# Three-layer compressed interaction network on one core: aligned buffers, whole four-tile units for cast and subtraction, and another order of work on every engine

## The chip, the cores and the metric

The kernel runs on one core of one Trainium2 chip. The metric is the device time of one execution in microseconds (us), as the median of repeated executions. A difference within 0.2% (about 4 us here) counts as no change.

## What is computed

```python
# x: (2048, 32, 32) f32; W0: (128, 32*32); W1: (128, 64*32); W2: (1, 64*32)
h = x; directs = []
for i, (W, b) in enumerate(zip((W0, W1, W2), (b0, b1, b2))):
    O, H = W.shape[0], h.shape[1]
    z = einsum('bhd,bmd,ohm->bod', h, x, W.reshape(O, H, 32))
    z = relu(z + b[None, :, None])
    if i < 2: h, direct = z[:, :O//2, :], z[:, O//2:, :]
    else:     direct = z
    directs.append(direct)
return sum(concatenate(directs, axis=1), axis=-1)      # (2048, 129)
```

Every layer multiplies each feature of `h` with each feature of `x`, element by element, and contracts the products with the weights. Layer 1 (64 features of `h`, 32 of `x`, 128 outputs) is most of the work.

## The kernel before

**Tiling.** The 2048x32 pairs (b, d) are the columns. They are cut into 128 chunks of 512 columns. A chunk `c` is `k = c mod 4` of its group `i`; 4 chunks share the buffers `xlo` and `direct`. Partitions hold the products of pairs of features, 128 at a time: one such block of 128x512 is called a tile.

**Layer 1** has 16 tiles per chunk, in eight units. P and R have four tiles each, Q and S two, A, B, C, D one. P, Q, A, B use the first copy of h (`ha`), R, S, C, D the spread one (`hb`); both lie in PSUM. A tile of P, Q, R or S is made so: VectorE multiplies (`mult`, L626, result `prod1` in SBUF, the whole unit in one instruction); ScalarE casts to fp32r (`cast`, L478, `prodh`), GpSimd subtracts the cast from the product (`low`, L341, `prodl`), both two tiles at a time. A tile of A to D goes another way: `mult_dp` (L635, into the one PSUM tile `dp`), `cast_dp` (L484) on ScalarE, `low_dp` (L640) on VectorE. Then TensorE runs `unit` (L416), three matmuls per tile with 512 columns each: high weights with `prodh`, high weights with `prodl`, low weights with `prodh`; 48 per chunk, all accumulated in one bank `z1[k % 2]`.

`prod1`, `prodh` and `prodl` have one buffer per tile, so for each unit of the next chunk the multiplication waits for the subtraction (`s_lo`) and the cast waits for TensorE's use (`s_used`). `dp` is one tile for all four of A to D, so each of their multiplications waits for the subtraction of the unit before.

**Layer 0** of chunk c+2 runs in TensorE's step c (`layer0`, L404, L406, L407: eight f32 matmuls and two fp32r ones); its products come from one VectorE instruction of 128x2048 (L620), out of `xps`, the PSUM copy of x (`copy_x`, L471). `out0` (L490) writes its result to `direct`; `copy_ha` (L497) and, after the queue of SyncE (SP) has spread the rows over the partitions by DMA (`spread_hb`, L227), `copy_hb` (L504) put h into PSUM. `out1` (L518, L519) reads the finished bank of layer 1.

**Layer 2** runs once in four chunks: `layer2_u` (L425) on TensorE, `layer2` (L646) on VectorE, `layer2_sum` (L430), `out2` (L523), `reduce2` (L652). Once in four chunks GpSimd also makes the pairs of layer 0, `product16` and `low16`, with `round16` on ScalarE between them.

**Order.** All engines run written-out programs, four chunks to a loop body, and wait on semaphores. What an engine does within a chunk is exactly the order of calls in its `step`. TensorE before: Q C B [sum] A P, layer 0, R S [u] D.

**Addresses.** Tensors lie one behind the other in each partition. `prod1flat` has 6240 words, so the tensors behind it (`prodh`, `prodl`, `direct`, `hbs`, `h2`, `v`) start 384 bytes past a multiple of 512; `z2s` and `z2c` (64 bytes each) bring `sums` and the weights back to a multiple of 512.

Of the kernel before, what the change touches and what calls it, by code (L numbers as in the profile page):

```python
# [5 lines left out]
F32 = mybir.dt.float32  # L6
# [10 lines left out]
def cin_kernel(nc, r_x, W0, b0, W1, b1, W2, b2, out):  # L17
# [22 lines left out]
    COUNT = {"P": 4, "R": 4, "Q": 2, "S": 2, "A": 1, "B": 1, "C": 1, "D": 1}  # L40
    TILE0 = {"P": 4, "R": 4, "Q": 2, "S": 2, "A": 0, "B": 1, "C": 0, "D": 1}
    SIDE = {"P": 0, "R": 1, "Q": 0, "S": 1, "A": 0, "B": 0, "C": 1, "D": 1}
    LOWS = {"P": 2, "R": 2, "Q": 1, "S": 1, "A": 1, "B": 1, "C": 1, "D": 1}
    NPROD = 12

    def tiles(n):
        return slice(FIRST[n], FIRST[n] + COUNT[n])

    def part(n, j):
        return slice(FIRST[n] + 2 * j, FIRST[n] + 2 * j + 2)  # L50

    with ExitStack() as ctx:  # L52
        def sb(name, shape, dtype=F32):
# [15 lines left out]
        prod16 = sb("prod16", [P, C])  # L69
        prod16r = sb("prod16r", [P, C], F32R)  # L70
        WDBL = 3 * F * (2 * F + 1)
        prod1flat = sb("prod1", [P, max(NPROD * C, WDBL)])
        prod1 = prod1flat[:, 0:NPROD * C].rearrange("p (t n) -> p t n", n=C)
        prodh = sb("prodh", [P, 2 * NT, C], F32R)
        prodl = sb("prodl", [P, 2 * NT, C], F32R)
# [2 lines left out]
        h2 = sb("h2", [P, 2, C])  # L78
        v = sb("v", [P, C])
        z2 = v[0:BUFS, :]  # L80
        z2s = sb("z2s", [P, CB])
        z2c = sb("z2c", [P, CB])
        sums = sb("sums", [P, B])

        w0raw = h2[:, :, :].rearrange("p a n -> p (a n)")
# [15 lines left out]
        small = sb("biases_and_qsel", [P, 7])  # L101
        b0s, b1s, b2s = (small[:, n:n + 1] for n in range(3))
        ident = sb("ident", [P, P])
        qsel = small[:, 3:7]

        z0 = ps("z0", [P, C])
# [84 lines left out]
        def known(c):  # L191
            return isinstance(c, int)
# [11 lines left out]
        def _(sp):  # L204
# [38 lines left out]
            def step(i, k):  # L243
                c = BUFS * i + k
                if not known(c) or c + 3 < NC:
                    sp.wait_ge(s_xps, c + 3)
                    load_x4(c + 3)
                if not known(c) or c + 1 < NC:
                    spread_hb(c + 1, (k + 1) % BUFS)
                if not known(c) or c + 7 < NC:  # L250
                    sp.wait_ge(s_rows, 16 * (c + 7 - BUFS) + 16)
                    if not known(c) or c + 8 < NC:
                        copy_rows(c + 8, 0, s_rows)
                    sp.wait_ge(s_rep, 16 * c + 48)
                    repeat_rows(c + 7)
                elif c + 7 == NC:
                    sp.wait_ge(s_rep, 16 * (NC - BUFS))
                if not known(c) or c + 2 < NC:
                    sp.wait_ge(s_p1["R"], c + 1)
                    load_hi(c + 2, k)  # L260
                if k == 0 and (not known(i) or i + 1 < NS):
                    sp.wait_ge(s_p16, i + 1)
                    load_pairs(i + 1)
                if k == 2:
                    if not known(i) or i >= 1:
                        sp.wait_ge(s_v, i)
                    load_xq(i)
                if not known(c) or c + BUFS < NC:
                    sp.wait_ge(s_dp, 4 * c + 4)
                    load_lo(c + BUFS, k)  # L270
                if k == 3 and (not known(i) or i >= 1):
                    store_z2(i - 1)
# [45 lines left out]
        def _(pool):  # L318
# [17 lines left out]
                nc.gpsimd.tensor_tensor(prod16r[half, :], prod16[half, :], prod16r[half, :].bitcast(F32),  # L336
                                        ALU.subtract).then_inc(s_l16, 1)

            def low(n, j, c):
                pool.wait_ge(s_hi[n], LOWS[n] * c + j + 1)  # L340
                nc.gpsimd.tensor_tensor(prodl[:, part(n, j), :], prod1[:, part(n, j), :],  # L341
                                        prodh[:, part(n, j), :].bitcast(F32), ALU.subtract).then_inc(s_lo[n], 1)

            def step(i, k):
                c = BUFS * i + k
                pairs = k == 2 and (not known(i) or i + 1 < NS)
                if pairs:
                    product16(i + 1)
                low("P", 0, c)
                low("Q", 0, c)  # L350
                low("P", 1, c)
                if pairs:
                    pool.wait_ge(s_lo["P"], LOWS["P"] * c + 2)
                    low16(i + 1)
                    pool.wait_ge(s_l16, i + 2)
                low("R", 0, c)
                low("R", 1, c)
                low("S", 0, c)

            pool.wait_ge(s_cst, 6)  # L360
            product16(0)
# [14 lines left out]
        def _(pe):  # L376
# [30 lines left out]
                nc.tensor.matmul(z0[:, :], w16l[:, k, :], prod16r[:, :], start=False, stop=True).then_inc(s_z0, 1)  # L407

            def unit(n, c, k, first=False, last=False):
                pe.wait_ge(s_lo[n], LOWS[n] * (c + 1))  # L410
                z = z1[k % 2][:, :]
                for t in range(FIRST[n], FIRST[n] + COUNT[n]):
                    passes = ((w1Th[:, t, :], prodh[:, t, :]), (w1Th[:, t, :], prodl[:, t, :]),
                              (w1Tl[:, t, :], prodh[:, t, :]))
                    for m, (w, p) in enumerate(passes):
                        mm = nc.tensor.matmul(z, w, p, start=first and t == FIRST[n] and m == 0,  # L416
                                              stop=last and t == FIRST[n] + COUNT[n] - 1 and m == len(passes) - 1)
                mm.then_inc(s_used[n], 1)
# [13 lines left out]
            def step(i, k):  # L432
                c = BUFS * i + k
                later = not known(i) or i >= 1
                if not known(c) or c >= 2:
                    pe.wait_ge(s_z1r, c - 1)
                unit("Q", c, k, first=True)
                unit("C", c, k)
                unit("B", c, k)
                if k == 1 and later:  # L440
                    layer2_sum(i - 1)
                unit("A", c, k)
                unit("P", c, k)
                if not known(c) or c + 2 < NC:
                    layer0(c + 2, (k + 2) % BUFS, i + (k + 2) // BUFS)
                unit("R", c, k)
                unit("S", c, k)
                if k == 0 and later:
                    layer2_u(i - 1)
                unit("D", c, k, last=True)  # L450

            layer0(0, 0, 0)
            layer0(1, 1, 0)
# [12 lines left out]
        def _(act):  # L466
# [3 lines left out]
                    act.wait_ge(s_p0, c)  # L470
                nc.scalar.copy(xps[:, :], x4[:, :]).then_inc(s_xps, 1)  # L471

            def cast(n, j, c):
                if j == 0:
                    act.wait_ge(s_p1[n], c + 1)
                    if not known(c) or c >= 1:
                        act.wait_ge(s_used[n], c)
                nc.scalar.copy(prodh[:, part(n, j), :], prod1[:, part(n, j), :]).then_inc(s_hi[n], 1)  # L478

            def cast_dp(n, c):  # L480
                act.wait_ge(s_dp, 4 * c + "ABCD".index(n) + 1)
# [18 lines left out]
            def copy_hb(c):  # L500
                act.wait_ge(s_hbs, 48 * c + 48)
                if not known(c) or c >= 1:
                    act.wait_ge(s_dp, 4 * c)
                nc.scalar.copy(h1[1][:, :], hbs[:, :]).then_inc(s_hb, 1)  # L504

            def round16(g):
# [3 lines left out]
                nc.scalar.copy(prod16r[:, :], prod16[:, :]).then_inc(s_h16, 1)  # L510

            def out1(c, k, g):
                act.wait_ge(s_used["D"], c + 1)
                if not known(g) or g >= 1:
                    act.wait_ge(s_u, g)
                z = z1[k % 2]
# [8 lines left out]
            def step(i, k):  # L525
                c = BUFS * i + k
                cast_dp("A", c)
                if k == 2 and (not known(i) or i >= 1):
                    out2(i - 1)
                cast("P", 0, c)  # L530
                cast("Q", 0, c)
                cast_dp("B", c)
                if not known(c) or c + 2 < NC:
                    copy_x(c + 2)
                if not known(c) or c + 1 < NC:
                    out0(c + 1, (k + 1) % BUFS)
                cast("P", 1, c)
                if k == 2 and (not known(i) or i + 1 < NS):
                    round16(i + 1)
                cast_dp("C", c)  # L540
                cast("R", 0, c)
                cast("S", 0, c)
                cast_dp("D", c)
                if not known(c) or c + 1 < NC:
                    copy_ha(c + 1, (k + 1) % BUFS)
                cast("R", 1, c)
                if not known(c) or c + 1 < NC:
                    copy_hb(c + 1)
                if not known(c) or c >= 1:
                    out1(c - 1, (k - 1) % BUFS, i + (k - 1) // BUFS)  # L550

            for half in range(2):
                act.dma_start(w0raw[H * half:H * half + H, :], W0[H - H * half:O - H * half, :]).then_inc(s_w0, 16)
# [35 lines left out]
        def _(dve):  # L589
# [32 lines left out]

            def mult(n, c, k):
                if not known(c) or c >= 1:
                    dve.wait_ge(s_lo[n], LOWS[n] * c)
                nc.vector.tensor_tensor(prod1[:, tiles(n), :],  # L626
                                        h1[SIDE[n]][:, :].unsqueeze(1).broadcast_to([P, COUNT[n], C]),
                                        x_of(n, k), ALU.mult).then_inc(s_p1[n], 1)
# [32 lines left out]
            def step(i, k):  # L661
# [5 lines left out]
                mult_dp("A", c, k)  # L667
                dve.wait_ge(s_xhi[k % 2], 64 * (BUFS // 2 * i + k // 2 + 1))
                mult("P", c, k)
                mult("Q", c, k)  # L670
                low_dp("A", c)
                mult_dp("B", c, k)
                dve.wait_ge(s_hb, c + 1)
                mult("R", c, k)
                if k == 2 and later:
                    reduce2(i - 1)
                low_dp("B", c)
                mult_dp("C", c, k)
                mult("S", c, k)
                low_dp("C", c)  # L680
                mult_dp("D", c, k)
                if k == 1 and later:
                    layer2(i - 1)
                if not known(c) or c >= 2:
                    reduce(c - 2, (k - 2) % BUFS)
                low_dp("D", c)

            dve.wait_ge(s_trc, 2)
# [42 lines left out]
```

## Time and profile before

| | |
|---|---|
| time, median of 3 | 2071.14 us (2070.71 to 2071.33) |
| profiled execution, its own time | 2071.62 us |
| span of its instructions | 2069.7 us |
| TensorE matmul busy | 2021.9 us, 98% |
| VectorE busy | 1929.7 us, 93% |
| GpSimd busy | 1899.2 us, 92% |
| ScalarE busy | 1653.1 us, 80% |
| mean granted TensorE clock | 0.994 |

The span is the time from the first instruction to the last; the time of the execution is 1.9 us more. In the rows, PE is the matmul side of TensorE, PEld its weight loads, DVE VectorE, ACT ScalarE, POOL GpSimd, SPq the DMA queue of SyncE. L416 is line 416 of the kernel before.

### The profile page before, as it was taken

To read this page: it belongs to the slowest core of one execution; us is meant where nothing else is said; L and a number is where in the kernel's file an instruction comes from. 1 tells how busy PE (TensorE), PEld (TensorE's weight loads), DVE (VectorE), ACT (ScalarE), POOL (GpSimd) and SP (SyncE) were. 2 spreads that over 40 slices of the span, in tenths; PEclk is the share of its full clock that TensorE was granted. 3 is DMA by queue.
4 is the path that set the end of the run, shared out by engine and by line. 5 is a ranking of instruction groups with operands and counts; after the bars stand their busy time and mean duration, and the time that the engine had idled before them with its cause. 6 is when DMAs were issued, how large, how long until landed. Compare 5 with 4: busy or idle time off the path is not lost.

```text
span 2069.7 us, 31929 instructions
## 1 busy us (share of the span) xinstructions
PE 2021.9 (98%) x7656; PEld 1411.7 (68%) x7656; DVE 1929.7 (93%) x1879; ACT 1653.1 (80%) x2250; POOL 1899.2 (92%) x844
## 2 busy tenths in 40 slices
PE   3899999999999999999999999999999999999998
PEld 1676777677777667766767766777776777776675
DVE  4999999999999999999999999999999999999996
ACT  2888888888888888888888888888888888888885
POOL 0999999999999999999999999999999999999996
PEclk9899999999999999999999999999999999999999
DMA  8889878888888888887888788788788888888861
GB/s 202 181 184 201 184 178 195 194 181 196 184 185 187 194 188 188 183 192 185 189 199 185 177 196 189 183 199 184 179 195 193 184 194 183 187 186 193 186 156 34
DMA packets 286063, 380.48 MB, mean 184 GB/s; under 512 B 107552, under 2 KB 107552, under 8 KB 285792
## 3 DMA queue, kind: packets, MB, share of 16 engines
q1 hardware_dynamic: 285136, 378.72, 80.7%
q10 hardware_dynamic: 912, 1.59, 0.2%
q8 instruction: 6, 0.10, 0.0%
q14 instruction: 9, 0.07, 0.0%
HBM read 345.53 MB, written 17.84 MB: 176 GB/s over the span
## 4 chain that ended last, share of the span: by engine, by line
PE 96%; SPq 1%; POOL 1%; DMA 1%; ACT 0%; issue 0%; DVE 0%; POOLq 0%; DVEq 0%; ACTq 0%
PE z L416 69%; PE z L404 21%; PE uz L425 2%; PE uz L430 1%; PE z L407 1%; PE z L406 1%; POOL prodl L341 1%; DMA x_chunks<-in_r_x_dram 1%; SPq L214 0%; SPq L207 0%; SPq L218 0%; DMA hbs<-direct 0%; ACT prodh L478 0%; SPq L233 0%; POOLq L52 0%
## 5 line engine op out<-in xcount | busy, mean ns | idle before, releaser
L341 POOL TENSOR_TENSOR prodl<-prod,prodh 128x1024 fp32r<-128x1024 f32 x768 | 1818.3, 2406 | 126.4 <-ACT prodh L478 124.0
L478 ACT CAST prodh<-prod 128x1024 fp32r<-128x1024 f32 x768 | 800.8, 1047 | 179.8 <-PE z L416 85.9
L416 PE MATMUL z<-prodh,w1Th 128*128 128x512 f32 x2048 | 816.4, 399 | 15.4 <-POOL prodl L341 15.4
L416 PE MATMUL z<-prodh,w1Tl 128*128 128x512 f32 x2048 | 810.0, 396 | 0.0
L416 PE MATMUL z<-prodl,w1Th 128*128 128x512 f32 x2048 | 808.8, 395 | 0.0
L416 PEld LDWEIGHTS z<-prodh,w1Th 128*128 128x128 f32 x2048 | 385.7, 188 | 157.2 <-issue 54.0
L404 PE MATMUL z<-prod,w0T 128*128 128x512 f32 x1024 | 465.0, 597 | 7.4 <-DVE prod L620 6.0
L416 PEld LDWEIGHTS z<-prodh,w1Tl 128*128 128x128 f32 x2048 | 385.4, 188 | 92.1
L416 PEld LDWEIGHTS z<-prodl,w1Th 128*128 128x128 f32 x2048 | 386.0, 188 | 89.5
L640 DVE TENSOR_TENSOR prodl<-dp,prodh 128x512 fp32r<-128x512 f32 x512 | 349.7, 683 | 75.0 <-ACT prodh L484 74.9
L484 ACT CAST prodh<-dp 128x512 fp32r<-128x512 f32 x512 | 299.5, 585 | 132.2 <-DVE dp L635 101.1
L404 PEld LDWEIGHTS z<-prod,w0T 128*128 128x128 f32 x1024 | 195.5, 191 | 206.5 <-issue 193.3
L620 DVE TENSOR_TENSOR prod<-xps,xlo 128x2048 f32<-128x2048 f32 x128 | 292.2, 2283 | 12.2 <-ACT xps L471 10.8
L626 DVE TENSOR_TENSOR prod<-hb,xhi 128x2048 f32<-128x2048 f32 x128 | 291.9, 2280 | 0.0
L626 DVE TENSOR_TENSOR prod<-ha,xhi 128x2048 f32<-128x2048 f32 x128 | 291.8, 2280 | 0.0
L635 DVE TENSOR_TENSOR dp<-hb,xlo 128x512 f32<-128x512 f32 x256 | 179.1, 700 | 8.8
L635 DVE TENSOR_TENSOR dp<-ha,xlo 128x512 f32<-128x512 f32 x256 | 177.8, 695 | 4.9 <-ACT ha L497 0.5
L626 DVE TENSOR_TENSOR prod<-hb,xlo 128x1024 f32<-128x1024 f32 x128 | 155.4, 1214 | 0.0
L626 DVE TENSOR_TENSOR prod<-ha,xlo 128x1024 f32<-128x1024 f32 x128 | 155.2, 1213 | 0.0
L497 ACT COPY ha<-direct 64x512 f32<-64x512 f32 x256 | 149.6, 584 | 4.7
L490 ACT ACTIVATE direct<-z,biases_and_qsel 128x512 f32<-128x512 f32 x128 | 88.2, 689 | 32.6 <-PE z L407 28.5
L406 PE MATMUL z<-prod16r,w16h 128*128 128x512 f32 x128 | 101.5, 793 | 0.5 <-POOL prod16r L336 0.5
(58 smaller groups left out, 795.7 us busy)
## 6 DMA issues: line engine op xcount, KB each, us to landing
xlo<-x_chunks SPq DMA_DIRECT2D x512, 256.0 KB, 6.3
xhi<-x_chunks SPq DMA_DIRECT2D x512, 256.0 KB, 4.2
x<-x_chunks SPq DMA_DIRECT2D x512, 64.0 KB, 1.9
hbs<-direct SPq DMA_DIRECT2D x256, 64.0 KB, 2.0
hbs<-direct SPq DMA_DIRECT2D x128, 128.0 KB, 2.3
x_chunks<-in_r_x_dram SPq DMA_DIRECT2D x132, 64.0 KB, 2.4
xa<-x_chunks SPq DMA_DIRECT2D x64, 128.0 KB, 4.9
xb<-x_chunks SPq DMA_DIRECT2D x64, 128.0 KB, 4.4
```

The source lines that it names most:

```text
L341: nc.gpsimd.tensor_tensor(prodl[:, part(n, j), :], prod1[:, part(n, j), :], prodh[:, part(n, j), :].bitcast(F32), ALU.subtract).then_inc(s ...
L404: nc.tensor.matmul(z0[:, :], w0T[:, t, :], prod0[:, t, :], start=(t == 0), stop=False)
L406: nc.tensor.matmul(z0[:, :], w16h[:, k, :], prod16r[:, :], start=False, stop=False)
L416: mm = nc.tensor.matmul(z, w, p, start=first and t == FIRST[n] and m == 0, stop=last and t == FIRST[n] + COUNT[n] - 1 and m == len(passes) ...
L478: nc.scalar.copy(prodh[:, part(n, j), :], prod1[:, part(n, j), :]).then_inc(s_hi[n], 1)
L484: nc.scalar.copy(prodh[:, FIRST[n], :], dp[:, :]).then_inc(s_dh, 1)
L490: nc.scalar.activation(direct[:, k, :], z0[:, :], RELU, bias=b0s[:, :]).then_inc(s_r0, 1)
L497: last = nc.scalar.copy(h1[0][H * half:H * half + H, :], direct[H:O, k, :])
L620: nc.vector.tensor_tensor(prod0[:, :, :], xps[:, :].unsqueeze(1).broadcast_to([P, T0, C]), xlo[:, k, :, :], ALU.mult).then_inc(s_p0, 1)
L626: nc.vector.tensor_tensor(prod1[:, tiles(n), :], h1[SIDE[n]][:, :].unsqueeze(1).broadcast_to([P, COUNT[n], C]), x_of(n, k), ALU.mult).then ...
L635: nc.vector.tensor_tensor(dp[:, :], h1[SIDE[n]][:, :], xlo[:, k, TILE0[n], :], ALU.mult).then_inc(s_dp, 1)
L640: nc.vector.tensor_tensor(prodl[:, FIRST[n], :], dp[:, :], prodh[:, FIRST[n], :].bitcast(F32), ALU.subtract).then_inc(s_lo[n], 1)
```

## The change

`prod1flat` grows to 6272 words and `z2s` and `z2c` move behind `ident`, so that the six tensors named above start at a multiple of 512 bytes. `cast` and `low` take a whole unit in one instruction (2048 elements per partition for P and R, in place of twice 1024). The calls stand in another order on TensorE, ScalarE, VectorE and GpSimd; the waits follow: the last reader of a chunk's `xlo` and `hb`, and the last unit in the bank, is now S in place of D. What runs ahead of the first chunk is not touched.

```diff
-        prod1flat = sb("prod1", [P, max(NPROD * C, WDBL)])
+        prod1flat = sb("prod1", [P, -(-WDBL // P) * P])
...
-        z2s = sb("z2s", [P, CB])
-        z2c = sb("z2c", [P, CB])
         sums = sb("sums", [P, B])
...
         ident = sb("ident", [P, P])
+        z2s = sb("z2s", [P, CB])
+        z2c = sb("z2c", [P, CB])
...
# SP, step
-                    sp.wait_ge(s_dp, 4 * c + 4)
+                    sp.wait_ge(s_p1["S"], c + 1)
                     load_lo(c + BUFS, k)
...
# GpSimd
-            def low(n, j, c):
-                pool.wait_ge(s_hi[n], LOWS[n] * c + j + 1)
-                nc.gpsimd.tensor_tensor(prodl[:, part(n, j), :], prod1[:, part(n, j), :],
-                                        prodh[:, part(n, j), :].bitcast(F32), ALU.subtract).then_inc(s_lo[n], 1)
+            def low(n, c):
+                pool.wait_ge(s_hi[n], c + 1)
+                nc.gpsimd.tensor_tensor(prodl[:, tiles(n), :], prod1[:, tiles(n), :],
+                                        prodh[:, tiles(n), :].bitcast(F32), ALU.subtract).then_inc(s_lo[n], 1)
...
-                low("P", 0, c)
-                low("Q", 0, c)
-                low("P", 1, c)
+                low("P", c)
+                low("Q", c)
                 if pairs:
-                    pool.wait_ge(s_lo["P"], LOWS["P"] * c + 2)
+                    pool.wait_ge(s_lo["Q"], c + 1)
                     low16(i + 1)
                     pool.wait_ge(s_l16, i + 2)
-                low("R", 0, c)
-                low("R", 1, c)
-                low("S", 0, c)
+                low("R", c)
+                low("S", c)
...
# TensorE, step
-                unit("Q", c, k, first=True)
+                unit("A", c, k, first=True)
                 unit("C", c, k)
-                unit("B", c, k)
                 if k == 1 and later:
                     layer2_sum(i - 1)
-                unit("A", c, k)
+                unit("B", c, k)
+                unit("Q", c, k)
+                if k == 0 and later:
+                    layer2_u(i - 1)
                 unit("P", c, k)
                 if not known(c) or c + 2 < NC:
                     layer0(c + 2, (k + 2) % BUFS, i + (k + 2) // BUFS)
                 unit("R", c, k)
-                unit("S", c, k)
-                if k == 0 and later:
-                    layer2_u(i - 1)
-                unit("D", c, k, last=True)
+                unit("D", c, k)
+                unit("S", c, k, last=True)
...
# ScalarE
-            def cast(n, j, c):
-                if j == 0:
-                    act.wait_ge(s_p1[n], c + 1)
-                    if not known(c) or c >= 1:
-                        act.wait_ge(s_used[n], c)
-                nc.scalar.copy(prodh[:, part(n, j), :], prod1[:, part(n, j), :]).then_inc(s_hi[n], 1)
+            def cast(n, c):
+                act.wait_ge(s_p1[n], c + 1)
+                if not known(c) or c >= 1:
+                    act.wait_ge(s_used[n], c)
+                nc.scalar.copy(prodh[:, tiles(n), :], prod1[:, tiles(n), :]).then_inc(s_hi[n], 1)
```

The orders in one chunk, as the calls stand in `step` (in brackets what comes once in four chunks; P0 is the first half of P):

| engine | before | after |
|---|---|---|
| TensorE | Q C B [sum] A P, layer 0, R S [u] D | A C [sum] B Q [u] P, layer 0, R D S |
| ScalarE | A [out2] P0 Q B, copy_x, out0, P1 [round16] C R0 S D, copy_ha, R1, copy_hb, out1 | A, copy_x, P B, out0 [out2] Q C R [round16] D, out1, copy_ha, S, copy_hb |
| VectorE (x: multiply, x-: subtract) | layer 0, A P Q A- B R [reduce2] B- C S C- D [layer2] reduce D- | layer 0, A P A- Q B R B- C reduce C- [layer2] D S [reduce2] D- |
| GpSimd | [product16] P0 Q P1 [low16] R0 R1 S | [product16] P Q [low16] R S |

## Rows read from the trace of the kernel before

**Rows 1.** The page: busy us and share of each engine; granted TensorE clock in tenths.
```profile
PE 2021.9 (98%) x7656; PEld 1411.7 (68%) x7656; DVE 1929.7 (93%) x1879; ACT 1653.1 (80%) x2250; POOL 1899.2 (92%) x844
...
PEclk9899999999999999999999999999999999999999
```
**Rows 2.** The chain that ended last, 205 to 280 us: start us, length us, what.
```profile
210.56 11.20 PE z L416 x48
221.76 3.43 PE z L404 x8
225.19 0.23 PE z L406
225.42 0.24 PE z L407
225.66 11.15 PE z L416 x48
...
259.99 1.01 PE uz L425 x4
...
264.69 0.95 PE uz L430 x2
...
273.22 7.00 PE z L416 x30
```
**Rows 3.** Who waited for whom: us in total, times, longest us.
```profile
PE z L416 <- POOL prodl L341: 15.4, 3, 13.2
ACT hb L504 <- DMA hbs<-direct: 13.7, 1, 13.7
```
**Rows 4.** Busy time of each engine from 880 to 1040 us.
```profile
880.00:1040.00 160.00, 160.00 (x605) 110.69 (x604) 152.27 (x149) 131.09 (x179) 151.33 (x68) 1.00 0.83 190
```
**Rows 5.** Groups by line and shape: busy us, mean ns of one, idle before.
```profile
L341 POOL TENSOR_TENSOR prodl<-prod,prodh 128x1024 fp32r<-128x1024 f32 x768 | 1818.3, 2406 | 126.4 <-ACT prodh L478 124.0
L478 ACT CAST prodh<-prod 128x1024 fp32r<-128x1024 f32 x768 | 800.8, 1047 | 179.8 <-PE z L416 85.9 <-DVE prod L626 82.9
...
L640 DVE TENSOR_TENSOR prodl<-dp,prodh 128x512 fp32r<-128x512 f32 x512 | 349.7, 683 | 75.0 <-ACT prodh L484 74.9
L484 ACT CAST prodh<-dp 128x512 fp32r<-128x512 f32 x512 | 299.5, 585 | 132.2 <-DVE dp L635 101.1 <-PE z L416 27.9
...
L620 DVE TENSOR_TENSOR prod<-xps,xlo 128x2048 f32<-128x2048 f32 x128 | 292.2, 2283 | 12.2 <-ACT xps L471 10.8 <-DMA xlo<-x_chunks 1.4
...
L626 DVE TENSOR_TENSOR prod<-ha,xhi 128x2048 f32<-128x2048 f32 x128 | 291.8, 2280 | 0.0
...
L635 DVE TENSOR_TENSOR dp<-ha,xlo 128x512 f32<-128x512 f32 x256 | 177.8, 695 | 4.9 <-ACT ha L497 0.5
...
L626 DVE TENSOR_TENSOR prod<-ha,xlo 128x1024 f32<-128x1024 f32 x128 | 155.2, 1213 | 0.0
L497 ACT COPY ha<-direct 64x512 f32<-64x512 f32 x256 | 149.6, 584 | 4.7
...
L490 ACT ACTIVATE direct<-z,biases_and_qsel 128x512 f32<-128x512 f32 x128 | 88.2, 689 | 32.6 <-PE z L407 28.5
...
L336 POOL TENSOR_TENSOR prod16r<-prod,prod16r 64x512 fp32r<-64x512 f32 x32 | 41.4, 1292 | 3.3 <-ACT prod16r L510 0.9
```
**Rows 6.** Instructions in order of time, PE, the first chunk of layer 1.
```profile
57.15 0.80 PE L416 MATMUL z<-prodh,w1Th 128*128 128x512 f32 x1 [13.21 <-POOL prodl L341]
...
62.43 0.59 PE L416 MATMUL z<-prodh,w1Th 128*128 128x512 f32 x1
```
**Rows 7.** Instructions in order of time, ACT, the same stretch.
```profile
50.23 0.59 ACT L504 COPY hb<-hbs 128x512 f32<-128x512 f32 x1 [13.70 <-DMA hbs<-direct]
```
**Rows 8.** Instructions in order of time, PE, the last chunk.
```profile
2043.40 0.40 PE L416 MATMUL z<-prodh,w1Tl 128*128 128x512 f32 x1
2045.53 0.47 PE L416 MATMUL z<-prodh,w1Th 128*128 128x512 f32 x1 [1.73 <-POOL prodl L341]
...
2052.51 0.50 PE L416 MATMUL z<-prodh,w1Th 128*128 128x512 f32 x1 [0.47 <-POOL prodl L341]
```

More of the change, by code:

```diff
@@ L42, in cin_kernel @@
     SIDE = {"P": 0, "R": 1, "Q": 0, "S": 1, "A": 0, "B": 0, "C": 1, "D": 1}
-    LOWS = {"P": 2, "R": 2, "Q": 1, "S": 1, "A": 1, "B": 1, "C": 1, "D": 1}
     NPROD = 12
@@ L47, in tiles @@
         return slice(FIRST[n], FIRST[n] + COUNT[n])
-    def part(n, j):
-        return slice(FIRST[n] + 2 * j, FIRST[n] + 2 * j + 2)
     with ExitStack() as ctx:
@@ L409, in unit @@
             def unit(n, c, k, first=False, last=False):
-                pe.wait_ge(s_lo[n], LOWS[n] * (c + 1))
+                pe.wait_ge(s_lo[n], c + 1)
                 z = z1[k % 2][:, :]
@@ L502, in copy_hb @@
                 if not known(c) or c >= 1:
-                    act.wait_ge(s_dp, 4 * c)
+                    act.wait_ge(s_p1["S"], c)
                 nc.scalar.copy(h1[1][:, :], hbs[:, :]).then_inc(s_hb, 1)
@@ L512, in out1 @@
             def out1(c, k, g):
-                act.wait_ge(s_used["D"], c + 1)
+                act.wait_ge(s_used["S"], c + 1)
                 if not known(g) or g >= 1:
@@ L527, in step @@
                 cast_dp("A", c)
+                if not known(c) or c + 2 < NC:
+                    copy_x(c + 2)
+                cast("P", c)
+                cast_dp("B", c)
+                if not known(c) or c + 1 < NC:
+                    out0(c + 1, (k + 1) % BUFS)
                 if k == 2 and (not known(i) or i >= 1):
                     out2(i - 1)
[L530 to L537, printed above, removed]
+                cast("Q", c)
+                cast_dp("C", c)
+                cast("R", c)
                 if k == 2 and (not known(i) or i + 1 < NS):
                     round16(i + 1)
-                cast_dp("C", c)
-                cast("R", 0, c)
-                cast("S", 0, c)
                 cast_dp("D", c)
+                if not known(c) or c >= 1:
+                    out1(c - 1, (k - 1) % BUFS, i + (k - 1) // BUFS)
                 if not known(c) or c + 1 < NC:
                     copy_ha(c + 1, (k + 1) % BUFS)
-                cast("R", 1, c)
+                cast("S", c)
                 if not known(c) or c + 1 < NC:
                     copy_hb(c + 1)
-                if not known(c) or c >= 1:
-                    out1(c - 1, (k - 1) % BUFS, i + (k - 1) // BUFS)
             for half in range(2):
@@ L624, in mult @@
                 if not known(c) or c >= 1:
-                    dve.wait_ge(s_lo[n], LOWS[n] * c)
+                    dve.wait_ge(s_lo[n], c)
                 nc.vector.tensor_tensor(prod1[:, tiles(n), :],
@@ L669, in step @@
                 mult("P", c, k)
+                low_dp("A", c)
                 mult("Q", c, k)
-                low_dp("A", c)
                 mult_dp("B", c, k)
@@ L674, in step @@
                 mult("R", c, k)
+                low_dp("B", c)
+                mult_dp("C", c, k)
+                if not known(c) or c >= 2:
+                    reduce(c - 2, (k - 2) % BUFS)
+                low_dp("C", c)
+                if k == 1 and later:
+                    layer2(i - 1)
+                mult_dp("D", c, k)
+                mult("S", c, k)
                 if k == 2 and later:
                     reduce2(i - 1)
[L677 to L685, printed above, removed]
                 low_dp("D", c)
```

## The prediction, made before the changed kernel was run

> **What bounds the kernel now.** I read the page first [rows 1]: TensorE is busy 98% of the span, VectorE 93, GpSimd 92, with 90% or more of the full clock granted in all slices but the second. Three engines near the top decide nothing by shares alone, so I went to the chain of work that ended last [rows 2]. From one chunk to the next it stays on TensorE: 48 matmuls of layer 1 (11.20 us, 0.233 us each), eight of layer 0 (3.43), two more (0.47), and again; no other engine and no wait stands between. The list of waits says the same [rows 3]: TensorE waited for GpSimd three times in all, 15.4 us together, and the single rows put these at the first chunk (13.21 us [rows 6]) and twice in the last (1.73 and 0.47 [rows 8]). From 57.15 to 2043.6 us TensorE takes one matmul after the other. Its four-chunk period is 273.22 - 210.56 = 62.66 us [rows 2], 15.67 per chunk. Two plain chunks take 15.10 each, the two that hold layer 2 about 16.2.
>
> In such a period VectorE has 0.952 x 15.67 = 14.9 us of work per chunk, GpSimd 0.946 x 15.67 = 14.8, ScalarE 12.8 [rows 4]. They follow TensorE, with 0.8, 0.9 and 2.9 us to spare.
>
> So the middle, 126 chunks, gets shorter only if TensorE's own work does, and longer only if another engine comes too late. The change touches no matmul: 48 + 10 per chunk and layer 2 as before.
>
> **The aligned buffers.** They move `prodh` and `prodl`, which the 48 matmuls stream. Is the 0.233 us a price of their odd start? L406 and L407 stream `prod16r`, which already starts at a multiple of 512 bytes, and take 0.23 and 0.24 [rows 2]. I take nothing for alignment. On the other engines the rows leave no more: the cast into `prodh` (585 ns) and `copy_ha` into PSUM (584), the subtraction into `prodl` (683) and the product into `dp` (695) [rows 5]. Lower bound of the cost: a gain, which is a rival below; upper bound nothing.
>
> **The merged instructions.** Cast: 1047 ns for 1024 elements, 585 for 512, so 462 per 512 more: 585 + 3 x 462 = 1.97 us for 2048, in place of 2.09. Subtraction: 2406 for 1024, 1292 for 512 (64 partitions), so 1114 per 512: 2406 + 2228 = 4.63 us for 2048; the upper end is twice 2406 = 4.81, or at the worst rate per element that a row shows (1292/512) 5.17. I take 4.65, in line with the slope. This saves about 2 x 0.12 us per chunk on ScalarE and 2 x 0.17 on GpSimd, both with time to spare: worth nothing. What it costs is latency: GpSimd starts on P only when all of P is cast, and TensorE's Q, which GpSimd does behind P, comes later.
>
> **The tightest loop through it.** TensorE ends P, ScalarE casts the next P (1.97), GpSimd subtracts P (4.65) and then Q (2.41): 9.0, some 9.2 with three handovers. TensorE meanwhile does layer 0 (3.90), R, D, S (21 x 0.233 = 4.9), A, C, B (2.1): 10.9 until it wants Q. Room: 1.7 us. Before it was 1.05 + 2.41 + 2.41 = 5.9 against 3.90 + 4.9 = 8.8, room 2.9. The change spends 1.2 us of cover, and keeps 1.7.
>
> **The other orders, in one period.** Let a be TensorE's start on chunk c in the new order. It ends A at 0.7, C 1.4, B 2.1, Q 3.5, P 6.3, layer 0 10.2, R 13.0, D 13.7, S 15.1. For chunk c+1 the others then run, with the durations of [rows 5] and instructions that don't wait overlapping by 0.08:
> - ScalarE: P cast once used, 6.3 to 8.3; B to 8.8; `out0` after layer 0, 10.2 to 10.9; Q to 12.0; C to 12.5; R once used, 13.0 to 15.0; D to 15.5; `out1` to 16.9; `copy_ha` to 18.1; S to 19.1; `copy_hb` to 19.7. `cast_dp` A and `copy_x` follow by 20.9, and the next P may start at 21.4 to 22.
> - GpSimd: P 8.4 to 13.0, Q to 15.4, R to 20.1, S to 22.5. TensorE wants Q at 17.2 (plain chunk), P at 18.6, R at 25.3, S at 28.8: early by 1.8, 5.6, 5.2, 6.3.
> - VectorE: its last instruction, `low_dp` D, waits for the cast of D and ends at 16.2; so it starts layer 0's product at about 0.5 to 1 and ends it by 3.3, wanted at 6.3. C's subtraction ends by 13.3, TensorE wants it at 15.8. Layer 2's product follows by 14, wanted at 17.6 (k = 1). `mult` R (5 us after A's) finds `hb` ready.
> - GpSimd's pairs add 2.6 us in the chunk k = 2: S ends 2.6 later, at 8.9 of the next chunk, P starts 0.6 late there, and Q is early by 1.2 still. `round16` (a cast) stands behind R on ScalarE; what queues behind it is D, whose subtraction TensorE wants 10 us later.
> - SP: `load_lo` now waits for S's product in place of D's, 1.2 us later, the last in its step; nothing queues behind it but the next `load_x4`, which waits for `copy_x` anyway, and `xlo` has four buffers. `copy_x` comes earlier. `spread_hb` waits for `out0`, at 10.9 as layer 0 sets it, and `copy_hb` wants it 8 us later.
>
> Nothing comes late by these rows, the closest is Q with 1.2 us. The middle: 0.
>
> **The start.** Everything ahead of `copy_hb` 0 is the same, and it holds ScalarE until 50.8 us [rows 7]; behind it the new order decides. ScalarE: A 51.4, `copy_x` 52.0, P 54.0, B 54.6, `out0` 55.3, Q 56.3. VectorE used to multiply Q while it waited; now Q stands behind A's subtraction: A- 52.1, Q 53.3, B 54.0, R 56.3, B- 57.0, C 57.7; cast C 58.3, C- 59.0. GpSimd: P 58.7, Q 61.1. TensorE does A alone at 52.1, then waits for C until 59.0, in place of Q at 57.15. Before, the first 12 matmuls ran at 1.2 GHz, 57.15 to 62.43, 0.44 each [rows 6]. With 12 again: 59.0 + 5.3 + 33 x 0.233 + 3.9 = 75.9 for chunk 0's end, against 57.15 + 5.3 + 36 x 0.233 + 3.9 = 74.7; C is about 0.3 earlier with the overlaps, so +0.9. If the clock rises at 62.4 as before: +0.2. I take 0.9, since the engine idles before it in both.
>
> **The end.** Chunk 126 has no layer 0, so TensorE is through it in 11.2 us, and the others are late. Before: chunk 126 starts at 2043.63 - 11.2 = 2032.4; chunk 127 waits for Q until 2045.53 and for R until 2052.51 [rows 8], then 21 matmuls: 2057.4, 25.0 after chunk 126's start. Now, in the same frame: A at 11.2, C's subtraction at 13.3 (wait 1.4), B to 14.8, Q from GpSimd at 15.4 (wait 0.6), P to 19.7, R from GpSimd at 20.1 (wait 0.4), and 21 matmuls: 25.0. Equal; bounds, from the waits: -2.5 (none left) to +1.5. What follows the last matmul is the same.
>
> **Sum.** The profiled execution took 2071.62 us, 0.48 over the median, with a span of 2069.7. Middle 0, start +0.9, end 0: span 2070.6, and on the median 2071.14 + 0.9 = **2072.0 us**. The likeliest case by itself spans 2069.0 to 2074.0. A difference under 0.2%, 4.1 us, can't be told from none here.
>
> **Rival 1: the aligned buffers speed TensorE.** If the fp32r matmuls ran at a higher rate, the next engine would bind: VectorE, 14.9 per chunk in place of 15.67, so at most 126 x 0.77 = 97 us, 1974 us. Against it stand the 0.23 and 0.24 of the matmuls whose stream is aligned already. The Trainium skill (TensorE: Matmul & The Clock Gate, "Wait — 56ns, not 53.3ns?") has a warm matmul of 512 columns at 215.7 ns; this trace has 233, so something holds these, and by that rule alone VectorE would become the bound as just said. Chance 0.04.
>
> **Rival 2, slower: GpSimd becomes the bound.** Its period is 8 x 4.65 + 8 x 2.41 + 2.6 = 59.1 of 62.66 us. The merged instruction decides from (62.66 - 2.6 - 19.3)/8 = 5.1 us on. The worst rate per element, 5.17, is past it: the period is then 63.3, longer by 0.6, 31.5 times: +19 us, 2091. The slope from 1292 to 2406 and the 3.6 us to spare speak against. Chance 0.06.
>
> **Rival 3, slower: the dp chain.** C is now TensorE's second unit, and VectorE does its subtraction 9.9 us behind layer 0's product, while TensorE has 9.5 from its layer 0 to C. That holds only while VectorE leads by over 0.4 us; I find 3. If ScalarE's stretch from `out0` to C came 2.5 us later than above, TensorE would wait in each chunk; at 0.3 us a chunk that is +38 us, 2109. Chance 0.04.
>
> **How the numbers follow.** No change within 0.2%: 0.85, my case. Slower 0.10 (rivals 2 and 3). Faster 0.05 (rival 1, 0.04, and an end without waits beside a quicker start, 0.01). The range for 8 in 10 is the likeliest case with a microsecond or two on either side for the rhythm of the start: 2068 to 2076. The other cases lie far off and together hold under 0.2.
>
> **What the profile after would show.** Right: the chain in mid-run on PE alone, 48 matmuls in 11.2 us and a four-chunk period of 62.66; no wait of PE L416 between some 76 and 2040 us; L341 with 128x2048 at 4.6 to 4.7 us, L478 at 1.97; PE idle about 52 to 59 us, then C; waits of 2 to 2.5 us in the last chunk. Wrong: a period other than 62.66, by 0.1 us for each 3 us of time; matmuls under 0.23 us apart (rival 1); GpSimd without idle time (rival 2); PE waiting for L640 in each chunk (rival 3).

## The result, and the profile after

The changed kernel takes 2036.87 us (median of 4, 2036.1 to 2037.39), the kernel before on the same chip 2071.23: 0.9834 of it, interval 0.9817 to 0.9851, faster by 34.4 us. The forecast was 2072.0 and no change. The profiled execution took 2037.39 us with a span of 2035.6.

The page of the changed kernel, busy time and clock:
```profile
PE 1988.5 (98%) x7656; PEld 1410.1 (69%) x7656; DVE 1910.5 (94%) x1879; ACT 1584.4 (78%) x1994; POOL 1865.0 (92%) x588
...
PEclk8899999999999999999999999999999999999999
```
TensorE's share of the span is that of [rows 1], and the matmuls are as many, 7656; but TensorE is busy 33.4 us less. In mid-run the granted clock is the same, 1.00, in both kernels: the stretch of [rows 4] reads here (busy us of PE, PEld, DVE, ACT and POOL, then clock, DMA share and GB/s)
```profile
880.00:1040.00 160.00, 160.00 (x619) 114.03 (x618) 153.73 (x151) 127.84 (x161) 151.75 (x48) 1.00 0.86 192
```
The chain, in the stretch of [rows 2] (start us, length us, what):
```profile
208.93 10.88 PE z L410 x48
219.81 3.43 PE z L398 x8
223.24 0.23 PE z L400
223.47 0.23 PE z L401
...
238.49 8.16 PE z L410 x36
246.65 1.01 PE uz L419 x4
247.66 2.95 PE z L410 x12
...
270.48 9.52 PE z L410 x42
```
(L410 is L416 of before, L398 L404.) The chain is TensorE alone, as before. Layer 0 takes 3.43 us, as before; the 48 matmuls of layer 1 take 10.88, 0.2267 each, in place of 11.15 to 11.20, 0.2323 to 0.2333 each. The four-chunk period is 270.48 - 208.93 = 61.55 us, was 62.66: 1.11 less, 31.5 times, is about 35.0 us. The spans differ by 34.1. Read chunk by chunk, this is made up so: chunk 1 begins 0.7 us later (at 75.64, was 74.92), the 125 chunks up to chunk 126 take 34.6 less (1922.93, were 1957.51), and from there to the last matmul of layer 1 it takes 0.2 less (24.61, was 24.85). So the gain is a higher rate of the same matmuls; the waits at the start give a little of it back.

The merged instructions, by shape (busy us, mean ns, idle before):
```profile
L337 POOL TENSOR_TENSOR prodl<-prod,prodh 128x2048 fp32r<-128x2048 f32 x256 | 1185.4, 4631 | 121.4 <-ACT prodh L471 119.0
...
L471 ACT CAST prodh<-prod 128x2048 fp32r<-128x2048 f32 x256 | 488.4, 1908 | 169.4 <-PE z L410 128.0 <-DVE prod L617 37.9
```
For whom TensorE waited with layer 1 (us in total, times, longest), and the waits in the first and in the last chunk:
```profile
PE z L410 <- DVE prodl L631: 14.3, 3, 7.8
...
PE z L410 <- POOL prodl L337: 0.6, 2, 0.4
```
```profile
52.46 0.80 PE L410 MATMUL z<-prodh,w1Th 128*128 128x512 f32 x1 [7.81 <-DVE prodl L631]
...
59.06 0.80 PE L410 MATMUL z<-prodh,w1Th 128*128 128x512 f32 x1 [4.95 <-DVE prodl L631]
```
```profile
2011.87 0.50 PE L410 MATMUL z<-prodh,w1Th 128*128 128x512 f32 x1 [1.57 <-DVE prodl L631]
2013.96 0.50 PE L410 MATMUL z<-prodh,w1Th 128*128 128x512 f32 x1 [0.43 <-POOL prodl L337]
2018.51 0.50 PE L410 MATMUL z<-prodh,w1Th 128*128 128x512 f32 x1 [0.17 <-POOL prodl L337]
```
TensorE waits for layer 1's operands five times in all, and these five rows account for them: two at the start, three in the last chunk, none between.

### The profile page after: what moved, and what is told of

It reads as the page before. It is cut to its first block, busy times and chain, and to the rows that moved or that the text cites. A ratio compares the mean times of both kernels' runs of the same rounds, so it can differ in the third digit from the quotient of the medians.

```text
span 2035.6 us, 30941 instructions
## 1 busy us (share of the span) xinstructions
PE 1988.5 (98%) x7656; PEld 1410.1 (69%) x7656; DVE 1910.5 (94%) x1879; ACT 1584.4 (78%) x1994; POOL 1865.0 (92%) x588
## 4 chain that ended last, share of the span: by engine, by line
PE 96%; SPq 1%; DMA 1%; POOL 1%; DVE 0%; ACT 0%; issue 0%; DVEq 0%; ACTq 0%
PE z L410 69%; PE z L398 21%; PE uz L419 2%; PE uz L424 2%; PE z L401 1%; PE z L400 1%; POOL prodl L337 1%; DMA x_chunks<-in_r_x_dram 1%; SPq L210 0%; SPq L203 0%; SPq L214 0%; DMA hbs<-direct 0%; DVE prod L617 0%; SPq L229 0%; DVE prodl L631 0%
## 5 line engine op out<-in xcount | busy, mean ns | idle before, releaser
L337 POOL TENSOR_TENSOR prodl<-prod,prodh 128x2048 fp32r<-128x2048 f32 (+1 forms) x512 | 1782.8, 3524 | 121.4 <-ACT prodh L471 119.0
L471 ACT CAST prodh<-prod 128x2048 fp32r<-128x2048 f32 (+1 forms) x512 | 756.1, 1477 | 172.5 <-PE z L410 128.0
L410 PE MATMUL z<-prodh,w1Th 128*128 128x512 f32 x2048 | 806.8, 394 | 14.9 <-DVE prodl L631 14.3
L410 PE MATMUL z<-prodh,w1Tl 128*128 128x512 f32 x2048 | 798.6, 390 | 0.0
L410 PE MATMUL z<-prodl,w1Th 128*128 128x512 f32 x2048 | 798.0, 390 | 0.0
L410 PEld LDWEIGHTS z<-prodh,w1Th 128*128 128x128 f32 x2048 | 385.0, 188 | 147.2 <-issue 51.9
L398 PE MATMUL z<-prod,w0T 128*128 128x512 f32 x1024 | 466.0, 598 | 7.2 <-DVE prod L611 5.8
L410 PEld LDWEIGHTS z<-prodh,w1Tl 128*128 128x128 f32 x2048 | 385.1, 188 | 82.0
L410 PEld LDWEIGHTS z<-prodl,w1Th 128*128 128x128 f32 x2048 | 385.3, 188 | 79.0
L398 PEld LDWEIGHTS z<-prod,w0T 128*128 128x128 f32 x1024 | 195.6, 191 | 205.2 <-issue 193.6
```

Of the source, the lines that this page charges most:

```text
L337: nc.gpsimd.tensor_tensor(prodl[:, tiles(n), :], prod1[:, tiles(n), :], prodh[:, tiles(n), :].bitcast(F32), ALU.subtract).then_inc(s_lo[n], 1)
L398: nc.tensor.matmul(z0[:, :], w0T[:, t, :], prod0[:, t, :], start=(t == 0), stop=False)
L471: nc.scalar.copy(prodh[:, tiles(n), :], prod1[:, tiles(n), :]).then_inc(s_hi[n], 1)
```

## The experiments

All kernels ran beside the kernel before, on several chips, so times of different batches are compared by their ratio to it. Its median was 2072.13 us beside the first four (`layout_alone`, `orders_alone`, `all_moved`, `weights_moved`), 2072.56 (one execution) beside `sweep`, `sweep_fine` and `weights_256`, 2071.35 beside `kinds`, `early_spread` and `after_again`, 2071.25 beside `behind_f32`, `two_halves` and `old_orders_early`.

**1. Layout or orders?** The kernel before with the new layout only, and the changed kernel with the old layout:
```diff
 # layout_alone, against the kernel before
-        prod1flat = sb("prod1", [P, max(NPROD * C, WDBL)])
+        prod1flat = sb("prod1", [P, -(-WDBL // P) * P])
 # z2s, z2c: from ahead of sums to behind ident. orders_alone: the reverse, in the changed kernel
```


> The kernel before with only its buffers moved as in the change: orders and instruction sizes stay. Theory A (layout): the place of prodh and prodl relative to the other tensors sets the rate of the fp32r matmuls; they drop from 0.233 to 0.227 us each, the four-chunk period from 62.66 to about 61.4 us, the time to about 2032 to 2037 us. Theory B (order): the order and the whole-unit instructions of the other engines set the rate, by when they read and write SBUF; the matmuls stay at 0.233 and the time at 2071.

> The changed kernel with the old buffer layout: new orders, whole units. Theory A (layout): matmuls back at 0.233 us, period 62.66, time 2072 (the start costs 0.9 more than before). Theory B (order): matmuls at 0.227 and 2037 us.

`layout_alone`: 2038.44 us, ratio 0.984 (0.9823 to 0.9856). `orders_alone`: 2073.7 us, 1.0008 (0.9998 to 1.0017). The chains, first of layout_alone, then of orders_alone:
```profile
209.30 10.88 PE z L416 x48
220.18 3.43 PE z L404 x8
```
```profile
212.03 11.20 PE z L410 x48
223.23 3.43 PE z L398 x8
```
Theory A holds: the layout is the whole gain, within what can be told apart here. Orders and whole units alone move the time by 1.6 us the other way, within what can't be told from none.

**2. Which addresses?** Counted from the first tensor, modulo 512 bytes, the old layout had `prodh`, `prodl` and four more tensors at 384 and the rest, the weights too, at 0; the new one has all of these at 0. `all_moved` puts all of them at 384. `weights_moved` leaves the streams, and the other engines' buffers in front of the weights, where the change put them, and moves the weights of layer 1, with what lies behind them, to 384.
```diff
 # all_moved, against the changed kernel
+        pad = sb("pad", [P, 96])
         x4 = sb("x4", [P, C])
 # weights_moved (weights_256: [P, 64] in place of [P, 96])
+        pad = sb("pad", [P, 96])
         w1Th = sb("w1Th", [P, 2 * NT, O], F32R)
```


> The changed kernel with 384 bytes of padding ahead of all its tensors, so that all of them start at the address, modulo 512, at which prodh and prodl started before; relative to each other nothing moves. Theory A1 (relative): what counts is where the streamed buffers stand against the weights; matmuls stay at 0.227 us, 2037. Theory A2 (absolute): what counts is the streamed buffers' own address; matmuls at 0.233, 2072.

> The changed kernel with 384 bytes of padding ahead of the weights of layer 1 alone (w1Th, w1Tl): prodh and prodl stay where the change put them, relative to the weights they stand 128 bytes off, modulo 512, as before the change with the opposite sign. Theory A1 (relative): matmuls at 0.233 us or another slower rate, about 2072. Theory A2 (absolute, streamed buffers): 0.227, 2037.

> The changed kernel with 256 bytes of padding ahead of the weights of layer 1: stream and weights stand 256 bytes apart, modulo 512. If the period of the effect is 512 bytes: a slower rate than 0.227, about 2072 us. If it is 256 or less: 0.227 and 2037 us.

One execution each, so the rate of the matmuls in the chain says more than the time: `all_moved` 2036.64 us, `weights_moved` 2072.0, `weights_256` 2037.63. Their chains, in this order:
```profile
208.18 10.88 PE z L411 x48
```
```profile
213.03 11.16 PE z L411 x48
```
```profile
209.17 10.88 PE z L411 x48
```
Moving all does nothing. Moving the weights by 384 bytes, with the stream where it was, brings the slow rate back; by 256, not. So it is the distance between the streamed operand and the weights that counts, and 256 bytes apart is as good as none. That refutes A2, that the stream's own address counts, and the 512 in the change's own padding is twice what it needs.

**3. TensorE alone, all distances.** Two kernels of nothing but such matmuls; they leave the whole computation out:
```python
strm[:, 512 * (n % 6) + d // 4 : 512 * (n % 6) + d // 4 + 512]   # the stream, d bytes past
for n in range(56): nc.tensor.matmul(z, wts[:, n % 16, :], stream(n, d), ...)
```


> A kernel with nothing but fp32r matmuls of 512 columns, each with its own 128x128 weights, on random data, all other engines at rest; it leaves the whole computation out. 18 stretches of 56 matmuls; from one to the next only the stream's start against the weights' start moves, in steps of 32 bytes modulo 512. Theory A1 (relative place, TensorE alone): 12.7 us for 56 (0.227 each) in the stretches at 0, some 13.05 (0.233) at 128 and 384. Theory A3 (the slow rate needs the other engines' traffic): 12.7 in all stretches. Open: whether any offset is faster than 0, and where the slow ones end.

> The same kernel with stretches at offsets of 4, 8, 12, 16, 32, 64, 68, 144, 480, 496, 504 and 508 bytes, and 0 between them. If the two reads meet in one place for each whole 512 bytes, the rate changes already a few bytes off 0; if the unit is a larger block (32 or 64 bytes), the offsets inside it run like 0, at 12.7 us for 56.

The chain of `sweep`, 56 matmuls in each piece, at 0, 32, 64, 96, then at 224 and 256 bytes:
```profile
26.48 12.69 PE z L63 x56
39.17 13.07 PE z L65 x56
52.24 12.83 PE z L67 x56
65.07 13.07 PE z L69 x56
...
117.39 13.06 PE z L77 x56
130.45 12.72 PE z L79 x56
```
The chain of `sweep_fine` at 4 and 8 bytes, at 496, which is 16 short of 512, and at 64 and 68:
```profile
26.18 13.22 PE z L63 x56
39.41 13.05 PE z L65 x56
...
117.37 12.69 PE z L77 x56
...
168.71 12.82 PE z L85 x56
181.52 13.41 PE z L87 x56
```
The effect is there with all other engines at rest, so A3, that the slow rate needs their traffic, falls. In steps of 32 bytes its period is 256: 288 to 480 repeat 32 to 224 to within 0.02 us. None of the distances tried is faster than 0. Only 0, 256 and 496 give 12.7; most give 13.05 to 13.12 (3% more); 12, 16, 64, 320 and 508 lie between, at 12.8 to 13.0; 4, 504 and 68 cost the most, 13.22, 13.25 and 13.41. Four bytes off already cost 4%.

**4. Which matmuls?**

> TensorE alone again, 42 matmuls a stretch, three stretches (stream 0, 128, 0 bytes past the weights) for each of six kinds: fp32r with 512 columns, f32, bf16, fp32r with 256 columns, fp32r with 64-wide weights, fp32r with one weight tile for all. It leaves the whole computation out. Theory A4 (the weight load and the stream meet in one memory; the load paces fp32r matmuls): fp32r 512 is 0.227 and 0.233; f32, with one load for each 0.43 us, shows no difference; 256 columns are paced by the load and show as much or more in each; 64-wide weights show none and run near 0.214; one weight tile, if it is loaded again each time, differs as the first. Rival A5 (the stream alone is slowed by its place): 64-wide weights and f32 differ too, by 3%.

The chain of `kinds`, 42 matmuls a piece (f32 counts two for each): fp32r at 128 and 0; f32 at 0 and 128; bf16 at 0 and 128; 256 columns at 0 and 128; 64-wide weights at 0 and 128; one weight tile for all 42, at 0 and 128:
```profile
36.66 9.79 PE z L74 x42
46.45 9.54 PE z L76 x42
55.99 36.05 PE z L78 x84
92.04 36.05 PE z L80 x84
...
164.14 9.07 PE z L84 x42
173.20 9.06 PE z L86 x42
...
191.33 5.03 PE z L90 x42
196.36 4.99 PE z L92 x42
...
206.37 9.66 PE z L96 x42
216.03 9.63 PE z L98 x42
...
235.32 9.54 PE z L102 x42
244.86 9.79 PE z L104 x42
```
Of these only fp32r with 512 columns and full weights is slower at 128; one weight tile for all 42 differs as much (9.54 and 9.79). f32 and bf16 don't. A5, a stream slowed by its own place, is out, by this and by `weights_moved`. But A4, that the weight load paces these matmuls and meets the stream in one memory, missed too: 64-wide weights do not run near 0.214 us but at 0.230, slower than full ones at 0, and 256 columns, with twice the loads per column, do not differ as much or more but go slightly the other way. So that the distance counts is shown; why it does is open, and no run here shows where the two reads meet.

**5. Why the aligned rows before did not show it.**

> TensorE alone, 20 stretches of four f32 products (eight matmuls) and 14 fp32r ones with 512 columns, as behind layer 0; the fp32r streams stand 0 bytes past the weights in stretches 1 to 6 and 13 to 16, 128 bytes in 7 to 12 and 17 to 20. It leaves the whole computation out. Theory T: the first two fp32r matmuls behind f32 ones are at 0.231 to 0.234 us at either place, and the two places part only from the third on, at 0.227 and 0.233; so the two fp32r matmuls of layer 0 could not tell of the layout. Rival: the first two behind f32 already differ, and the rows of the kernel before were misread for another reason.

The chain of `behind_f32`: fp32r stretches 6 (at 0), 7 and 8 (at 128), 15 and 16 (at 0):
```profile
54.17 3.19 PE z L73 x14
...
60.79 3.26 PE z L73 x14
...
67.48 3.25 PE z L73 x14
...
114.20 3.19 PE z L73 x14
...
120.82 3.19 PE z L73 x14
```
The starts of the single matmuls tell where the 0.07 us comes from. The first starts while the f32 one before it still runs, so its own time is not read from starts; but from its start to that of the third it takes 864 to 865 ns in the settled stretches at 0 (2 to 6 and 14 to 16) and 855 to 865 in those at 128. The first two fp32r matmuls are thus no slower at 128 than at 0. The second and the third take 232 to 233 and 230 to 231 ns at 0, and only from the fourth on 226.7; at 128 the rest goes on at 232 to 234 in the mean. Theory T holds for the two that matter, the first and the second: behind f32 matmuls they cannot tell of the distance.

**6. Whole units and orders at the shorter period.**

> The changed kernel, with each cast and subtraction of P and R in two instructions of two tiles again, released together as in the change. If TensorE sets the pace alone, the 0.2 to 0.3 us a chunk that this puts on ScalarE and GpSimd is hidden: 2037 us. If the shorter period (61.55 us for four chunks) has made GpSimd's time tight, it shows as a longer period, some 2040 us or more.

> The kernel before with the layout of the change and the earlier spread of h, orders and instruction sizes as before. If the new orders and whole units give nothing: 2029 to 2031 us, as the changed kernel with the earlier spread. If they are what keeps TensorE fed at the shorter period: slower than that.

```diff
 # two_halves, against the changed kernel (the cast likewise)
-                nc.gpsimd.tensor_tensor(prodl[:, tiles(n), :], ...).then_inc(s_lo[n], 1)
+                for h in halves(n):
+                    last = nc.gpsimd.tensor_tensor(prodl[:, h, :], ...)
+                last.then_inc(s_lo[n], 1)
```
`two_halves`: 2038.17 us, 0.9839 (0.9822 to 0.9855), 48 matmuls in 10.88; the changed kernel itself has 0.9834 and, in `after_again`, 0.9835. `old_orders_early`: 2032.41, 0.981 (0.9794 to 0.9827), where `early_spread` (below: the same early start with the new orders) has 0.9803 (0.979 to 0.9817). That is 1.4 us above the 2029 to 2031 expected if orders and whole units give nothing, and less than can be told from none. Neither part shows a worth of its own, and the 48 matmuls take 10.88 in all these forms.

**7. The start.** In the changed kernel, too, `copy_hb` of chunk 0 holds ScalarE until the spread h lands.
```diff
 # early_spread, SP ahead of the first chunk
             load_lo(2, 2)
+            spread_hb(0, 0)
...
             load_lo(3, 3)
-            spread_hb(0, 0)
```


> The changed kernel with one step of SP moved ahead of the first chunk: the spread of chunk 0's h is issued behind the third load of xlo and ahead of the third load of x, some 6 us earlier. Theory S (the start hangs on the landing of hb, which holds ScalarE): the landing comes about 6 us earlier, all of the rest shifts with it, 2031 us. Rival: the DMA queues are full with the loads issued ahead of it, the landing stays within 1 us, 2036 us.

> The changed kernel itself, on the same chip as the last one, for comparison: 2036.9 us, and 0.9834 of the kernel before.

`early_spread`: 2030.65 us (2028.22 to 2031.99), 0.9803 (0.979 to 0.9817). `after_again`: 2037.6, 0.9835 (0.9821 to 0.9848). ScalarE's wait in the changed kernel and in early_spread, and TensorE's second unit in the latter:
```profile
50.58 0.59 ACT L497 COPY hb<-hbs 128x512 f32<-128x512 f32 x1 [13.86 <-DMA hbs<-direct]
```
```profile
41.25 0.59 ACT L497 COPY hb<-hbs 128x512 f32<-128x512 f32 x1 [8.50 <-DMA hbs<-direct]
```
```profile
49.74 0.79 PE L410 MATMUL z<-prodh,w1Th 128*128 128x512 f32 x1 [4.95 <-DVE prodl L631]
```
The landing comes 9.3 us earlier in these two profiled executions, and with it C (59.06 to 49.74); expected were 6. The medians differ by 7.0 us, and the profiled execution of `early_spread`, 2028.22, is the fastest of its five. `early_spread` is the fastest version run, ahead of both kernels.

## Why the prediction was wrong, point by point

- **What bounds the kernel: right.** TensorE alone, in both kernels. That the middle gets shorter only if TensorE's own work does is what happened; after the change VectorE has 153.73/160 x 15.39 = 14.8 us of work in a chunk of 15.39 and still follows.
- **The aligned buffers: the step that failed.** The prediction took "nothing for alignment" because L406 and L407, whose stream was aligned, took 0.23 and 0.24 us. The rows were right and the inference wrong: these two are the first behind f32 matmuls, and there the distance makes no difference (`behind_f32`). Single rows of two decimals could not have decided it either: 0.2267 and 0.2333 both print as 0.23. It also asked about the stream's own place; what counts is its distance from the weights (`weights_moved`, `all_moved`). The term, set to nothing, measures 0.30 us in an unbroken chunk (10.88 us, where the three of a period before took 11.15 to 11.20, 11.18 in the mean) and 1.21 in four; layer 2's two breaks in the run of matmuls cost 0.10 us more per period than before. What is left is the 1.11 us of the period, 35.0 us in all.
- **Rival 1** named the effect that came, faster matmuls by the new layout, with a chance of 0.04. Its 97 us was the bound that VectorE sets; the matmuls stopped at 0.2267, 35 us, and VectorE never became the bound (14.8 of 15.39 us). The TensorE page of the Trainium skill (TensorE: Matmul & The Clock Gate, "Wait — 56ns, not 53.3ns?") has 215.7 ns for bf16, and 42 of them took 9.06 us here, 215.7 each. An fp32r matmul of 512 columns with full weights takes 226.6 to 226.7 at best in every run here, so of the 17.6 ns by which the rows before lay above that figure the distance accounts for 6.6; the other 11 are open.
- **Merged instructions: right.** 4.65 forecast, 4.63 measured for the subtraction; the cast 1.97 and 1.91. Worth nothing: right (`two_halves`).
- **Orders, loops and queues: right in that nothing came late.** There is no wait in the middle, even with 0.28 us less per chunk. How much room each had is not read here.
- **Start and end: right in size.** A alone at 52.46 (forecast 52.1), C at 59.06 (59.0); waits at the end of 1.57, 0.43 and 0.17 (1.4, 0.6, 0.4). Chunk 1 begins 0.7 us later, with 33 matmuls before it 0.2 us faster in sum: 0.9 at the old rate, as forecast. The end, forecast equal, is 0.2 shorter with its 96 matmuls 0.6 faster in sum, so 0.4 longer at the old rate and within the bounds given. `orders_alone`, at the old rate throughout, has 1.6 more on the medians, which agrees within the noise.
- **Rivals 2 and 3** did not come: the 2048-element subtraction stays under the 5.1 us from which GpSimd would bind, and under the (61.55 - 2.6 - 19.3)/8 = 4.96 that the shorter period leaves.

Nearly the whole error is one term set to zero, whose other side was left to a rival with a chance of 0.04. The nearest row was taken for a proof where it was only two matmuls in a place of their own.

## What to carry to other kernels

Where TensorE is the bound, the time of one matmul is itself a cost to be explained: 0.2333 us where 0.2267 was to be had does not show in a busy share of 98%, before or after. For fp32r matmuls of 512 columns with 128x128 weights, place the streamed operand and the weights a multiple of 256 bytes apart within the partition; an odd-sized buffer between them is enough to lose 3% of each matmul, 1.7% of this kernel. And a row that is to exclude an effect must stand in the same surroundings as the instructions in question, in the middle of a run and not at its edge.

## What the hardware showed that was not expected

- fp32r matmuls of 512 columns with 128x128 weights take 226.7 ns when stream and weights stand 0, 256 or 496 bytes apart (modulo 512; 56 in 12.69 to 12.76 us), and up to 240 at other distances (56 in 13.41 us, 68 bytes), with no other engine at work.
- The Trainium skill (SBUF — State Buffer, "Who interferes with whom") has TensorE's two reads, of the stream and of the weights, as independent ports. For bf16 and f32 the runs agree (9.06 and 9.07 us; 36.05 and 36.05). For fp32r with 512 columns and full weights the two are not independent in time: the stream's rate depends on where the weights lie (12.7 and 13.07 us for 56), and the measurement decides.
- Narrower weights did not help: 64-wide ones take 0.230 us, more than full ones at distance 0 (0.227) and less than full ones at 128 (0.233).
